# Pool's indirect DMAs in the Dense stage: one of six VectorE events ahead of each, instead of two events a step

### What is the reference?

```python
h = relu(layernorm(x)); x = x + L0(h)   # typed attention: gathers h[src], h[dst], softmax per dst
h = relu(layernorm(x)); x = x + L1(h)   # difference and gate, two segment sums
h = relu(layernorm(x)); x = x + L2(h)   # agg = segment_sum(h[src], dst); (h + agg) @ W0, relu, @ W1
h = relu(layernorm(x)); x = x + L3(h)   # 4-head edge attention, Wf/Wo, second layernorm inside
```

### What was edited?

Both of Pool's loops call one function `turn(q)`, where `q` counts the DMAs' places, six to a step. DMA number 0 of a step waits for the event that was there before (`x2_done`), number 4 for the other one (`f1_done`), and the rest for four more semaphores that DVE already raised in each step for its neighbours: `total2`, `c3_done`, `hx_done`, `g1_done`. In DVE's order of work these six come in this order, all in the same step. Before, numbers 1 and 2 followed number 0 without a wait, and number 3 waited for `f1_done` with 4 and 5 behind it. In the gather loop the waits stood ahead of every second DMA. The scatters still run six to a step (66 steps), the gathers six to a step in the 32 that are left.

```diff
                 PACE = 6
+
+                def turn(q):
+
+                    step, event = q // PACE, q % PACE
+                    if event == 0:
+                        wait(pool, den.x2_done, step)
+                    if event == 1:
+                        wait(pool, den.total2, step)
+                    if event == 2:
+                        wait(pool, den.c3_done, step - 2)
+                    if event == 3:
+                        wait(pool, den.hx_done, step - 4)
+                    if event == 4:
+                        wait(pool, den.f1_done, step - 4)
+                    if event == 5:
+                        wait(pool, den.g1_done, step - 4)
+
                 for c in range(CH):
-                    if c % PACE == 0:
-                        wait(pool, den.x2_done, c // PACE, e.pool_passed)
-                    if c % PACE == PACE // 2:
-                        wait(pool, den.f1_done, c // PACE - 4)
+                    turn(c)
                     pool.indirect_dma_start(pairs, bass.IndirectOffsetOnAxis(ap=e.scat_ptr[:, c:c + 1], axis=0),
...
                     for u in range(TU):
-                        if u % 2 == 0:
-                            h = 2 * first + (count - first) * (2 * k + u // 2) // len(early)
-                            if h % 2 == 0:
-                                wait(pool, den.x2_done, h // 2)
-                            else:
-                                wait(pool, den.f1_done, h // 2 - 4)
+                        turn(PACE * first + PACE * (count - first) * (k * TU + u) // (len(early) * TU))
                         pool.indirect_dma_start(xd[i][:, u, :], None, e.T0,
```

### Where does the old version spend its time?

How to read it: one execution, slowest core, us unless ns; L and a number is a source line. 1 busy time by engine, 2 the same in 40 slices (tenths; PEclk the granted TensorE clock), 3 DMA queues, 4 the chain that set the end, 5 groups by cost and what they waited for, 6 DMA issues and landing times. The chain is left out here.

```text
span 5969.2 us, 70636 instructions
## 1 busy us (share of the span) xinstructions
PE 4262.8 (71%) x17681; PEld 2450.3 (41%) x17681; DVE 4405.8 (74%) x7837; ACT 2568.7 (43%) x8055; POOL 3441.9 (58%) x3159
## 2 busy tenths in 40 slices
PE   0577776678888859999455545655777778777876
PEld 0455554434444436666344422222333344444443
DVE  5688887789898879999577745655677666666665
ACT  0677776655555525555333322221223333333333
POOL 1566656567776600000677756765666477777776
PEclk9999998899999979999555555555788766666666
DMA  9333345434444449999343434545556421122110
GB/s 352 120 113 112 107 128 141 119 85 92 91 92 94 88 109 286 284 287 268 82 90 80 95 73 107 118 101 117 141 150 150 132 80 58 57 69 69 56 54 11
DMA packets 755010, 724.98 MB, mean 121 GB/s; under 512 B 520032, under 2 KB 527138, under 8 KB 745520
## 3 DMA queue, kind: packets, MB, share of 16 engines
q1 hardware_dynamic: 464224, 513.22, 30.9%
q0 software_dynamic: 101440, 90.01, 8.7%
q10 hardware_dynamic: 188944, 117.24, 6.4%
HBM read 450.28 MB, written 273.76 MB: 121 GB/s over the span
## 5 line engine op out<-in xcount | busy, mean ns | idle before, releaser
L1417 POOL DMA_INDIRECT df_hs<-u,keep_idx x392 | 415.0, 1059 | 873.7 <-POOLq L249 701.9
L832 POOL DMA_INDIRECT t<-keep_ptr_pay,keep_scat_ptr x392 | 407.3, 1039 | 338.9 <-issue 155.6
L1417 POOL DMA_INDIRECT hd_gat<-u,keep_idx x392 | 492.0, 1255 | 167.7 <-issue 116.2
L927 POOL DMA_INDIRECT sc_xg<-t,keep_gather x392 | 440.0, 1122 | 252.4 <-issue 122.8
L1417 POOL DMA_INDIRECT ml_gat<-u,keep_idx x392 | 394.8, 1007 | 252.7 <-issue 113.6
L1972 POOL DMA_INDIRECT out_x<-hd_x,keep_scat_out x392 | 435.7, 1111 | 166.5 <-issue 117.0
L1417 POOL DMA_INDIRECT pr_gat<-sd,keep_idxsd x392 | 406.6, 1037 | 205.4 <-issue 132.8
L1583 PE MATMUL df_ps_p<-keep_weights,df_prod 64*128 64x64 f32 x784 | 189.7, 421 | 270.1 <-ACT df_junk_p L1566 186.9
L1406 PE MATMUL at_ps_m<-at_vx,keep_msg_twice 128*128 128x512 f32 x784 | 361.5, 604 | 22.8 <-DVE at_vx L1297 22.8
L2115 PE MATMUL hd_ps_h<-keep_weights,hd_xb 128*128 128x128 f32 x784 | 247.2, 416 | 131.8 <-DVE hd_wn L2058 118.0
L709 ACT ACTIVATE den_dh<-den_dc,den_dn_rstd 128x64 f32<-128x64 f32 x1176 | 300.8, 335 | 89.9 <-DVE den_dn_rstd L235 78.4
(11 more groups left out here) (313 smaller groups left out, 12425.1 us busy)
## 6 DMA issues: line engine op xcount, KB each, us to landing
u<-den_dh SPq DMA_DIRECT2D x196, 256.0 KB
t<-tab_row ACTq DMA_DIRECT2D x98, 272.0 KB, 11.2
tab_x<-in_x SPq DMA_DIRECT2D x98, 256.0 KB
den_dx<-in_x SPq DMA_DIRECT2D x98, 256.0 KB
out_x<-den_dx SPq DMA_DIRECT2D x98, 256.0 KB
sc_et<-in_etype_row SPq DMA_DIRECT2D x98, 256.0 KB
at_v<-vt SPq DMA_DIRECT2D x196, 128.0 KB
at_et<-in_etype_row SPq DMA_DIRECT2D x98, 256.0 KB
```

The source lines that it names most:

```text
L832: pool.indirect_dma_start(pairs, bass.IndirectOffsetOnAxis(ap=e.scat_ptr[:, c:c + 1], axis=0), e.ptr_pay[:, c, :], None, bounds_check=NP * ...
L927: pool.indirect_dma_start(xg[i][:, u, :], None, e.T0, bass.IndirectOffsetOnAxis(ap=e.gather0[:, b.n, u:u + 1], axis=0), bounds_check=NP - ...
L1417: pool.indirect_dma_start(gat[i][:, u, :], None, table, bass.IndirectOffsetOnAxis(ap=idx_all[:, c:c + 1], axis=0), bounds_check=rows - 1, ...
```

### How fast was the old version?

| | |
|---|---|
| median of 3 runs | 5966.32 us (5965.99 to 5983.33) |
| profiled execution, its own time | 5971.02 us |
| span of its trace | 5969.2 us |
| mean granted TensorE clock | 0.781 |
| busy over the span | PE 71%, DVE 74%, ACT 43%, POOL 58% |
| line 832 (scatters), on Pool | x392, 407.3 us busy, 1039 ns each, 338.9 us idle before |
| line 847 (gathers), on Pool | x192, 202.3 us busy, 1054 ns each, 132.2 us idle before |

### What was predicted before the run?

It took Dense, where the change acts, as bound by DVE and one hand-over from ACT. Only irregular stalls would shrink: 5966 - 5 = about 5961 us, with a range of 5935 to 5982 us.

### What happened to the run time?

Change in run time: +0.70%.

| | before | after |
|---|---|---|
| median | 5972.93 us (5959.40 to 5989.18, 11 runs) | 6018.10 us (5991.81 to 6049.56, 11 runs) |
| span of the profiled execution | 5969.2 us | 6019.7 us |
| first scatter of Dense to first DMA of scores | 166.2 to 1163.2 us, 997.0 us | 165.0 to 1203.4 us, 1038.4 us |

The ratio is 1.0070, with a 95% interval of 1.0049 to 1.0092: the change costs about 45 us. Of the 50.5 us between the two spans, 41.4 us lie in Dense. The rest of the kernel took 4972.2 and 4981.3 us in these two traces, and from 4953.8 to 4981.2 us in three later ones, whose kernels differ from these in Dense at most, so its 9.1 us say nothing about the change.

What follows compares the result with a forecast made beforehand.

Steps and rivals of the forecast that it cites:

- Pool is no part of that chain.: In Dense: DVE's work and one ACT hand-over make the 8.93 us step; Pool has 40.31 us idle, DVE never awaits it.
- Six events only move the gap and shift single DMAs by one or two us. In an undisturbed step nothing on the path is added.: In Dense's steps: Pool's six DMAs already fill most of the 8.93 us, so undisturbed steps keep their length.
- About 55 us of irregular stalls, a tenth of it gained.: In Dense's disturbed steps: about 55 of DVE's 154.8 us of waits are irregular; fewer Pool transfers in flight save some 5 us.
- The way to the other side: In Dense: Pool, held at six points, catches up and bunches transfers against DVE's; stalls grow by a third, 5984 us; slower 0.16.

### Why was the prediction wrong?

It was wrong in time and in direction. It gave 5961 us, 5 us less than before, with a range of 5935 to 5982 us, and the changed kernel takes 6018.10 us against 5972.93 us before, 1.0070 (1.0049 to 1.0092).

**The main cause.** While GpSimd (Pool) issues indirect DMAs back to back, the signals by which TensorE (PE) tells the other engines that a product is done can reach them late, and whether they do depends much on where in a run they fall. Pool's six DMAs of a step follow each other with one gap a step in both kernels. Before, the run began 1.2 us ahead of the step's first operation, so PE's three signals were due in its third to fifth DMA; 60 of 92 steps took 8.93 us, with no wait for them. With an event for each DMA the gap moved behind the second of them, and the signals came at the end of the run: VectorE (DVE) and ScalarE started about 1.1 us late and 69 of 91 steps took 9.9 to 10.6 us. That is 76 us lost in those steps and 34 us given back in the longest ones. Two kernels with the same DMAs and one wait a step, which differ only in where the run begins, show it: 6030.13 us where the signals fall at the end of the run (14 of 92 steps under 9.05 us), 5967.94 us where the gap lies just ahead of them (67 of 92). With all of Pool's DMAs moved behind Dense, no step took more than 9.55 us.

**"Pool is no part of that chain."** This is the step that failed. It was read from the waits: DVE waits for nothing that Pool does, and Pool has 40 us to spare at the end of Dense. Both are true of the rows, and the second stayed true (40.81 us after). But the waits name who raises a semaphore, not what delays it. With Pool's DMAs behind Dense (on another chip, whose undisturbed step is also 8.93 us) the last group's first operation on DVE started at 1038.8 us instead of 1121.4 us, so, as an estimate, Pool cost the stage 83 us before the change. A sign of it stood in the prediction's own rows: 36.0 us of DVE's waits for "remote", a releaser without a name.

**"Six events only move the gap and shift single DMAs by one or two us. In an undisturbed step nothing on the path is added."** The first sentence was right, with one gap of 2.41 us a step in place of 1.17 us. The second drew the wrong conclusion from it: once the gap had moved, DVE waited about 1.1 us longer for PE in the ordinary step, which took 10.1 us. The prediction never asked what else falls where the gap went.

**"About 55 us of irregular stalls, a tenth of it gained."** The stalls came with Pool's DMAs too: none was left when these ran behind Dense. In the longest of the kernel before DVE is idle for 10.51 us ahead of line 676. Pool had been held for 13.83 us by one of SyncE's stores and then issued 16 DMAs with 0.30 us between them. The timeline of the kernel before, Pool's run and DVE:

```profile
887.69 1.00 POOL L847 DMA_INDIRECT den_xd<-t,keep_gather  x1 [13.83 <-DMA xd<-den_xd]
...
906.37 1.00 POOL L847 DMA_INDIRECT den_xd<-t,keep_gather  x1 [0.30 <-issue]
907.67 1.00 POOL L847 DMA_INDIRECT den_xd<-t,keep_gather  x1 [0.30 <-issue]
909.17 0.69 DVE L676 TENSOR_TENSOR den_dc<-den_ps_dm,den_dc 128x512 f32<-128x512 f32 x1 [10.51 <-remote]
914.05 1.23 POOL L847 DMA_INDIRECT den_xd<-t,keep_gather  x1 [5.38 <-DVE den_df L689]
```

DVE goes on 0.5 us after the last of them ends. As a gain the term was mis-sized, 5 us said against 34 us in the steps over 10.6 us, and beside fewer long steps the trace has fewer long runs of DMAs: from 218 us on five of 9 to 16, before seven of 11 to 20.

**The way to the other side.** It named Pool catching up after stalls and 5984 us, a price that lay outside the prediction's own range. Slower was the outcome, but not by that: the long steps shrank, and it was the ordinary step that grew.

**TensorE's clock.** It does not carry the loss. The mean granted clock from 230 to 1030 us fell from 0.93 to 0.86, between its levels of 1.2 and 2.4 GHz, and a low stretch lengthens a step: without Pool's DMAs 20 of 90 took 9.55 us in place of 8.93 us. But 29 of the 69 steps of 9.9 to 10.6 us had the full clock in their first 5 us, and they took 10.13 us in the mean against 10.17 us for the other 40. The step is as long at either level. Why more steps have low stretches when the signals are late was not shown.

**What stays open.** By which path Pool's DMAs hold back PE's signals, and not ScalarE's or DVE's, no run shows, nor whether it is their issue or their transfers. The place in the run is not the whole condition either. With one wait added to the kernel before (for line 676's event, ahead of the third DMA of six), on another chip, 63 steps had their run begin 1.2 us ahead of them, as before the change; 17 of them took under 9.05 us and 37 over 10.6 us. Whether that is the chip was not separated. The Trainium skill, TensorE: Matmul & The Clock Gate, in "The cost: per-tile semaphore tail", says that semaphore increments of finished matmuls serialize, each being a write to one register, and puts 26.3 ns on each. This case's traces agree that they come one behind another, but further apart: 0.06 us where three late ones come together, and about 0.75 us while Pool still issues (3.15, 3.92 and 4.67 us in the step of the kernel before that starts at 433.93 us). The Trainium skill, Perfetto Trace Analysis, in "Summary: the profiler window per engine type", lists the propagation of a semaphore as hidden from TensorE's rows and the data movement as hidden from the rows of a DMA that GpSimd issues. The rows here agree on TensorE: in one step of the changed kernel PE's recorded end, 504.43 + 1.05 us, is 2.2 us before its signal. The signals came 0.93 us after Pool's last DMA row of that step had ended; what Pool's DMA did in that time the row does not tell.

### What carries over to other kernels?

An engine that never appears in another's waits can still delay it: where two engines idle until the same instant, each waiting for a different signal of a third whose rows ended long before, look at what is issued meanwhile, Pool's indirect DMAs first. Rather than spreading such DMAs evenly, try the gap of their run just ahead of the signals that the bound engine waits for: here the same six DMAs gave 6030.13 or 5967.94 us by where their run began. Against the kernel before, at 5973.66 us on that chip, the better place gained nothing clear (0.9984, 0.9968 to 1.0001). Watch for long runs after a stall too; every step over 13 us of the kernel before had 11 and more DMAs in a row. To price such interference, move the suspect out of the stage and read the steps that are left.

### What did the runs show of the hardware?

- PE's signals are delayed by Pool's indirect DMAs and ACT's are not: in a step of the kernel after, ACT's h2 and h3 came at 2.14 and 3.58 us as before, PE's t2 at 5.02 in place of 3.18 us. Line 676 on DVE took 0.69 us in both kernels (medians, 128x512) and ACT's copy 0.58 and 0.59 us; it was the waits that grew.
- The wait can be much longer in a long run: about 1.1 us in steps where the signals fall at the end of six DMAs, 10.51 us behind sixteen of them. Length alone does not set it: in the kernel before, in a run of twenty from 847.09 to 873.86 us, DVE waited 5.96 us and went on at 865.91 us, before the run had ended.
- Chips differ by more than the change did: the kernel before took 6110.49 us on one and 5973.66 us on another, and on the slower one the kernels had more steps over 10.6 us (68 of 92 without the wait for c3_done, 51 with it added to the kernel before). That this effect is the chips' difference was not shown, since no trace of the kernel before was taken on the slower one.
